# Attention scores on 128 operand rows instead of 80 and 82, with cleared spare rows and a zero transfer per unit

### What does this kernel compute?

```python
# b = 16, s = 512, H = 16, D = 16, blocks of 32 keys
q, k = _rope(q, k)
k1 = k.reshape(b, H, 16, 32 * 16) @ k_lod1.T       # one key per block of 32
scores1 = einsum(q, k1_gathered) * SCALE           # top 8 blocks are kept
attend = (chosen_blocks | local_128) & causal
scores = einsum('bhqd,bhkd->bhqk', q, k) * SCALE
scores = where(attend, scores, -inf)
out = softmax(scores) @ v
x = x + out @ W_o.T + experts(layernorm(x))
```

### Which lines change?

Both score passes read all 128 rows of the stacks. Rows 64 to 127 of both stacks are cleared once by VectorE. Since rows 80 and 81 of `qst` now take part in the first pass, they have to be zero there: a block of zeros is stored to DRAM once, and each unit's stack load ends with a transfer of it into these two rows. The store is issued ahead of the first token load and waited for.

```diff
+    zrow_d = nc.dram_tensor("zero_rows", (2, HU, S), F32).ap()
...
+        s_zr = sem("stack_rows_cleared")
+        s_zd = sem("zero_rows_stored")
...
                     sp.dma_start(kst[c][HD * r:HD * r + HD].bitcast(F32), ks_d[c, r // 2].rearrange("h d t -> d h t")).then_inc(s_st[c], 16)
+                sp.dma_start(qst[c][80:82].bitcast(F32), zrow_d).then_inc(s_st[c], 16)
...
+            sp.wait_ge(s_zr, 2)
+            sp.dma_start(zrow_d, qst[1][80:82].bitcast(F32)).then_inc(s_zd, 16)
+            sp.wait_ge(s_zd, 16)
             tokens_in(0)
...
-                pe.wait_ge(s_st[c], 128 * b + 128)
+                pe.wait_ge(s_st[c], 144 * b + 144)
...
-                            nc.tensor.matmul(ps1[:, j, at:at + n], qst[c][0:80, h, P * t:P * t + P], kst[c][0:80, h, 0:n],
+                            nc.tensor.matmul(ps1[:, j, at:at + n], qst[c][:, h, P * t:P * t + P], kst[c][:, h, 0:n],
...
-                                nc.tensor.matmul(ps2[:, j, at:at + n], kst[c][0:82, h, P * t:P * t + P], qst[c][0:82, h, P * t:S],
+                                nc.tensor.matmul(ps2[:, j, at:at + n], kst[c][:, h, P * t:P * t + P], qst[c][:, h, P * t:S],
...
             for c in range(2):
-                nc.vector.memset(qst[c][64:80, :, 0:P].bitcast(F32), 0.0)
+                nc.vector.memset(qst[c][64:P].bitcast(F32), 0.0)
+                nc.vector.memset(kst[c][64:P].bitcast(F32), 0.0).then_inc(s_zr, 1)
+                dve.wait_ge(s_zr, c + 1)
                 for h in range(HU):
                     nc.vector.tensor_copy(kst[c][64:82, h, :], th[64:82, :])
```

### What does the profiler show before the change?

How to read it: one execution, slowest core, us unless ns; L and a number is a source line. 1 busy time by engine, 2 the same in 40 slices (tenths; PEclk the granted TensorE clock), 3 DMA queues, 4 the chain that set the end, 5 groups by cost and what they waited for, 6 DMA issues and landing times. The chain is left out here.

```text
span 3968.6 us, 56774 instructions
## 1 busy us (share of the span) xinstructions
PE 2864.9 (72%) x17473; PEld 2219.3 (56%) x17474; DVE 1802.8 (45%) x6032; ACT 944.5 (24%) x2133; POOL 1036.4 (26%) x1303
## 2 busy tenths in 40 slices
PE   3508889889889888889988888885999999400000
PEld 3506666557567566567666566653999999400000
DVE  7775454444544544545444544541333333333333
ACT  1102323322322322332332332331333333100000
POOL 0025022022021021121121120100333333477776
PEclk9996777877877787787687787786999999755555
DMA  3116335335235235235235335323555555444444
GB/s 119 53 47 147 69 75 105 58 71 107 55 76 104 53 81 100 54 86 97 55 88 90 62 88 84 68 51 149 165 169 170 170 169 169 135 124 125 125 124 116
DMA packets 287401, 401.97 MB, mean 101 GB/s; under 512 B 37533, under 2 KB 211878, under 8 KB 287037
## 3 DMA queue, kind: packets, MB, share of 16 engines
q1 hardware_dynamic: 191835, 230.89, 28.5%
q0 software_dynamic: 38448, 102.82, 8.5%
q10 hardware_dynamic: 57010, 67.19, 4.8%
HBM read 227.75 MB, written 174.20 MB: 101 GB/s over the span
## 5 line engine op out<-in xcount | busy, mean ns | idle before, releaser
L915 POOL DMA_INDIRECT xs_d<-xnb,idx x384 | 369.9, 963 | 1785.1 <-DMA xnb<-xn_d 1662.4
L1396 DVE TENSOR_REDUCE m<-ps 128x1 f32<-128x512 f32 (+2 forms) x768 | 359.0, 507 | 461.9 <-PE ps L1021 454.4
L1016 PE MATMUL ps<-kst,qst 80*128 80x512 f32 (+3 forms) x1024 | 475.0, 494 | 116.3 <-DVE m L1396 103.6
L1040 PE MATMUL ps<-qst,kst 82*128 82x512 f32 (+3 forms) x1024 | 478.3, 501 | 30.9 <-ACT p1T L1221 19.7
L533 POOL COPY wtile<-w_gate_up 128x512 f32 x416 | 243.2, 614 | 663.3 <-PE psG L501 391.9
L630 POOL DMA_INDIRECT yk<-y_d,idx x384 | 372.4, 970 | 153.2 <-issue 97.5
L501 PE MATMUL psG<-xT,wtile 128*128 128x128 f32 x3328 | 406.8, 276 | 0.0
L970 PEld LDWEIGHTS psA<-kf,lod 128*128 128x128 f32 x2048 | 388.4, 297 | 3.9 <-DVE split L1333 2.9
L501 PEld LDWEIGHTS psG<-xT,wtile 128*128 128x128 f32 x3328 | 389.0, 192 | 0.4 <-DVE xT L569 0.3
L970 PE MATMUL psA<-kf,lod 128*128 128x16 f32 x2048 | 387.2, 345 | 2.1 <-DVE split L1333 2.1
L1221 ACT ACTIVATE p0T<-ps 128x512 f32<-128x512 f32 x256 | 150.7, 597 | 973.5 <-PE ps L1045 970.8
(11 more groups left out here) (167 smaller groups left out, 4068.4 us busy)
## 6 DMA issues: line engine op xcount, KB each, us to landing
xrow<-xs_d SPq DMA_DIRECT2D x208, 256.0 KB, 2.7
y_d<-yrow ACTq DMA_DIRECT2D x208, 256.0 KB, 2.1
qst<-q_split SPq DMA_DIRECT2D x128, 256.0 KB, 10.1
kst<-k_split SPq DMA_DIRECT2D x128, 256.0 KB, 11.7
k_split<-split SPq DMA_DIRECT2D x64, 256.0 KB, 2.3
q_split<-split SPq DMA_DIRECT2D x64, 256.0 KB, 2.2
xin<-in_x SPq DMA_DIRECT2D x16, 512.0 KB, 6.1
xn_d<-xnorm SPq DMA_DIRECT2D x16, 512.0 KB, 2.9
```

The source lines that it names most:

```text
L915: nc.gpsimd.indirect_dma_start(xs_d, bass.IndirectOffsetOnAxis(ap=idx[:, t, k:k + 1], axis=0), xnb[:, t, :], None).then_inc(s_sc, 16)
L1016: nc.tensor.matmul(ps1[:, j, at:at + n], qst[c][0:80, h, P * t:P * t + P], kst[c][0:80, h, 0:n], start=True, stop=False)
L1040: nc.tensor.matmul(ps2[:, j, at:at + n], kst[c][0:82, h, P * t:P * t + P], qst[c][0:82, h, P * t:S], start=True, stop=False)
L1396: ins = nc.vector.tensor_reduce(m[:, heads[0], t:t + 1], ps1[:, j, at:at + n], AX.X, ALU.max)
```

### How fast was the old version?

| quantity | value |
|---|---|
| median of 3 runs | 3973.28 us (3967.99 to 3974.79) |
| the profiled execution's own time | 3970.41 us |
| its span | 3968.6 us |
| TensorE busy (matmul) | 2864.9 us, 72% |
| VectorE busy | 1802.8 us, 45% |
| ScalarE busy | 944.5 us, 24% |
| GpSimd busy | 1036.4 us, 26% |
| first-pass score matmuls (L1016) | 475.0 us, 1024 of them |
| second-pass score matmuls (L1040) | 478.3 us, 1024 of them |
| mean granted TensorE clock | 0.79 of full speed |

### What was expected?

The prediction took TensorE to set the pace in steady attention, with matmul durations unchanged. It added 14 us lost at the start of attention to 3973.3 us, giving about 3987 us, with a range of 3925 to 3998 us.

### Did it help?

Change in run time: -0.66%.

The changed kernel took 3945.46 us (median of 4 runs) beside 3972.65 us for the kernel before: a ratio of 0.9934, with a 95% interval of 0.9916 to 0.9951, or 27 us less. The profiled execution has a span of 3941.4 us (its own time 3943.51) and a mean granted clock of 0.824, against 3968.6 us and 0.790.

What follows compares the result with a forecast made beforehand.

Steps and rivals of the forecast that it cites:

- The start: Start of attention, once: four clears of 3.47 us, zero store and later token load delay TensorE 15.6 us, 14 us lost.
- The steady extra transfer: Attention's steady state: one more 32 KB transfer behind eight larger ones in the stack loads stays off the path.
- The step that failed: Attention's score matmuls: the extra rows leave streamed and weight columns as they are, so the same matmul durations were expected.
- the rival: In attention, full rows lift TensorE's 0.50 clock: up to 4.7 us in 16 batch elements, 75 us; chance one in three.
- The other argument against the rival: Attention: VectorE's row maxima and ScalarE's exponentials are close behind TensorE, which speaks against a gain from the clock; no size given.

### Why was the prediction wrong?

The forecast was 3987 us, 14 us slower, with one chance in three for a gain; the measured time is 3945 us, 27 us faster. It was inside the stated range, on the side that the forecast held to be less likely.

**The main cause.** Score matmuls on all 128 rows keep TensorE's clock up. In each batch element the time at 1.2 GHz fell from 65.1 to 49.2 us, and the mean granted clock of the kernel rose from 0.790 to 0.824. The matmul and weight-load durations at a given clock did not change (a weight load of 128 columns takes 190 ns at 2.4 GHz and 338 ns at 1.2 GHz with 82 or 128 rows). With all the additions kept and only the rows put back to 80 and 82, the kernel took 3973.9 us at a clock of 0.789, 1.0014 of the time before, against 0.9934 with full rows: the rows are worth 32 us.

The traces show the rows at work in two places, here for the second pass of the first half in the 14 middle batch elements. One is inside the pass: where it was entered at 0.50, the clock rose after 3.4 to 5.9 us with 128 rows, and with 82 rows only after 15.4 to 18.6 us, each time 1.4 to 4.7 us after the product with `v`, whose matmuls read 128 rows, had begun. The other is ahead of it: the pass was entered at 1.00 in 9 of 14 batch elements of the changed kernel, in 7 of 14 with 128 rows in the first pass alone and in 3 of 14 with all rows and part of ScalarE's work left out, but in none of the kernel before or of the kernels with 80 or 96 rows in the first pass.

The net gain is smaller than the gain in clock, because in the second pass of the first half it was lost again in a wait for ScalarE (below). Of the 45 us that the stretch of the score matmuls became shorter, the 14 middle batch elements give 32, the first 5 and the last 8. The last one is a control inside complete kernels: in other second passes ScalarE prepares 16 diagonal tiles for the next unit, but none follows here, and this pass took 16.6 us with full rows against 23.2 us before and 22.0 us with the old rows and all additions.

**The start, right.** The prediction priced four clears of 3.47 us, a store and a reordered token load at 15.6 us before TensorE can begin, and counted 14 of them. TensorE began 16.0 us later, and the first score matmul too, so all of it was lost. That the sum came so close is partly luck: the clears ended at 307.9 us and not at 306.0, the store took 2.8 us and not 2.2, and from the issue of the token load to TensorE's start it was 4.0 us and not 6.1. In the whole kernel less showed: with 80 and 82 rows and all the additions it was only 6 us slower than before.

**The steady extra transfer, taken as free.** No run isolates its cost. In the trace of the changed kernel no wait of TensorE ends on a stack load or on the transfer of zeros, and with the old rows and all additions the stage behind the start was not longer than before.

**The step that failed.** "I expect the same matmul durations" was held true for the kernel as a whole, and so the sum 3973 + 14 has no term for the clock, which stood beside it as a rival at one chance in three. At equal clock the step is true, but here the clock itself depended on the rows, and that was worth 32 us, twice the 16 us of the later start. The evidence stood in the rows read: 17 us at 0.50 although TensorE was busy throughout, with the operands at 82 rows. The prediction set against it that the same work had also held 1.00 for 11 us. But holding and rising are two different things, and an engine that is busy all the time and does not rise asks for a reason other than waiting. The other argument against the rival, that ScalarE's exponentials are close behind TensorE, was right: it is why the gain stayed small. With 96 rows the clock went from 0.789 to 0.802, with 128 rows to 0.824, though 80, 82 and 96 rows start the same three groups of 32.

**The rival's size, too large.** It put the gain at 4.7 us for each of 16 batch elements, 75 us, all in the second pass of the first half. The mechanism was right and the place was not. There the first 14 steps (of 20) fell from 18.1 to 13.2 us, close to the price, and the last six rose from 4.5 to 10.1 us: the pass is 0.7 us longer. TensorE came early to ScalarE, which was making 16 diagonal tiles (4.8 us, after 2.8 us of waiting for VectorE), waited up to 5.4 us, lost its clock in the wait and began the rest at 1.2 GHz. With ScalarE's tiles left out, in both halves, the same rows were worth 129 us (3827.1 against 3955.9 us), and the last six steps took 3.6 us. The 2.3 us that the changed kernel does save in a batch element come from other parts: 1.4 us in the first pass of the second half with its block keys, 0.9 us in the second half's second pass, 0.6 us in the rest, less the 0.7 us above.

**Why half the change was worse than none.** With 128 rows in the second pass only, the kernel took 4008.0 us, and with 96 rows in both 4002.1 us, both slower than before at a higher mean clock (0.804 and 0.802). Both enter the second pass at 1.2 GHz and rise in it: the 14 steps take 14.2 to 14.4 us, and the wait for ScalarE with the slow rest after it is paid in full, 9.5 to 9.8 us. Together that is 23.9 to 24.0 us against 22.6 us before, about 21 us over 16 batch elements, and the 16 us of the later start come on top. They lack the savings elsewhere that 128 rows in both passes bring.

**What stays open.** Why the additions with the old rows shorten the steady part by about 10 us of the medians, a third of what the rows are worth; the time of one batch element varies from 149.0 to 153.1 us within one execution of the kernel before, with the same code, so small shifts in time may do it, but no run shows it. Nor do the runs say by what rule rows count between 82 and 128, or why the wait for the maxima's transfer grew from 1.5 to 32.7 us.

### What carries over to other kernels?

Where TensorE is busy throughout and its granted clock still stays at half, look at how many rows its matmuls occupy: filling them with zeros cost no matmul time here. Then look at who is next in line, since here the faster burst ended in a wait of about 5 us and gave up both its gain and its clock. Leaving one block of ScalarE work out of the passes took 118 us more off the kernel with full rows (3945.5 to 3827.1 us). The result needs that work, so this is a bound for what moving it could bring, and moving it was not tried. And judge by time, not by mean clock: three of these kernels had a higher clock than before and were not faster.

### What did the runs show of the hardware that was not expected?

- Spare rows that hold only zeros keep the clock up all the same: with rows 82 to 127 zero in both operands, the time at 1.2 GHz per batch element was 49.2 us against 66.3 us with those rows left out.
- The effect of the two passes is joint, not a sum: 128 rows in one pass gave a clock of 0.802 (first) or 0.804 (second), in both 0.824, and in time 1 us more (first pass) and 34 us more (second pass) than 80 and 82 rows, but 32 us less together.
- The matmuls of the block keys (16 streamed columns for each 128-column weight load) read 128 rows and still ran slow: in the first pass of the second half they ran at 1.2 GHz from end to end, 13.4 us with TensorE busy without a pause, in all kernels whose first or second pass had fewer than 128 rows. With 128 rows in both they took 12.8 us, 12.1 of them at 1.2 GHz. So the rows are not all that counts.
